# Filling the second input half of every big stage by eight SBUF-to-SBUF transfers instead of eight ScalarE copies

**Profiler page.** How to read it: one execution, slowest core, us unless ns; L and a number is a source line. 1 busy time by engine, 2 the same in 40 slices (tenths; PEclk the granted TensorE clock), 3 DMA queues, 4 the chain that set the end, 5 groups by cost and what they waited for, 6 DMA issues and landing times.

```text
span 1017.6 us, 16305 instructions
## 1 busy us (share of the span) xinstructions
PE 1010.9 (99%) x4796; PEld 345.9 (34%) x4796; DVE 923.6 (91%) x524; ACT 744.9 (73%) x1256; POOL 888.1 (87%) x225
## 2 busy tenths in 40 slices
PE   9999999999999999999999999999999999999998
PEld 3333433333333333333333333333333333333334
DVE  6899998999989999899989989899898998999986
ACT  4777777777777768778687687786777767777772
POOL 5998979789797897978979788897989979899695
PEclk9999999999999999999999999999999999999999
DMA  9999394793938939298483975919669195792500
GB/s 221 233 230 228 82 226 103 165 222 77 232 80 186 211 87 230 59 205 191 110 188 81 227 169 129 232 37 227 147 153 223 43 228 125 173 203 66 125 0 8
DMA packets 66878, 156.75 MB, mean 154 GB/s; under 512 B 27776, under 2 KB 28160, under 8 KB 66816
## 3 DMA queue, kind: packets, MB, share of 16 engines
q1 hardware_dynamic: 65824, 154.72, 68.0%
q10 hardware_dynamic: 992, 1.44, 0.7%
HBM read 154.53 MB, written 1.57 MB: 153 GB/s over the span
## 4 chain that ended last, share of the span: by engine, by line
PE 96%; DMA 2%; SPq 2%; DVE 1%; issue 0%; ACT 0%
PE acc L772 67%; PE last_two L772 26%; DMA x0rot<-xt 2%; SPq L264 1%; PE acc L846 1%; PE xk L811 1%; PE acc L811 1%; DVE zv L479 0%; SPq L281 0%; SPq L257 0%; DVE sums L547 0%; SPq L287 0%; ACT act_sb L733 0%; DVE rows L449 0%; PE xk L846 0%
## 5 line engine op out<-in xcount | busy, mean ns | idle before, releaser
L404 POOL TENSOR_TENSOR zp<-x0rot,half 128x2048 f32<-128x2048 f32 x192 | 871.6, 4576 | 113.0 <-ACT half L599 105.7
L479 DVE TENSOR_TENSOR zv<-x0rot,xk 128x2048 f32<-128x2048 f32 x316 | 709.8, 2280 | 74.6 <-ACT xk L599 58.7
L772 PE MATMUL acc<-zv,w_sb 128*64 128x512 f32 x2120 | 552.3, 592 | 0.2 <-DVE zv L479 0.2
L772 PE MATMUL acc<-zp,w_sb 128*64 128x512 f32 x1128 | 347.0, 593 | 0.0
L599 ACT COPY half<-act_sb 32x512 f32<-32x512 f32 x504 | 310.6, 616 | 9.6 <-issue 2.4
L772 PEld LDWEIGHTS acc<-zv,w_sb 128*64 128x64 f32 x2120 | 178.5, 137 | 354.3 <-issue 335.8
L599 ACT COPY xk<-act_sb 32x512 f32<-32x512 f32 x504 | 292.6, 580 | 6.4
L772 PE MATMUL last_two<-zv,w_sb 128*64 128x512 f32 x880 | 224.8, 592 | 0.7 <-DVE zv L479 0.7
L479 DVE TENSOR_TENSOR zv<-x0rot,last_two 128x2048 f32<-128x2048 f32 x64 | 146.0, 2281 | 0.0
L772 PEld LDWEIGHTS acc<-zp,w_sb 128*64 128x64 f32 x1128 | 105.6, 137 | 107.8 <-issue 104.5
L772 PEld LDWEIGHTS last_two<-zv,w_sb 128*64 128x64 f32 x880 | 71.9, 137 | 144.5 <-issue 135.9
(11 more groups left out here) (54 smaller groups left out, 133.1 us busy)
## 6 DMA issues: line engine op xcount, KB each, us to landing
x0rot<-xt SPq DMA_DIRECT2D x374, 256.0 KB, 8.3
x0rot<-xt SPq DMA_DIRECT2D x256, 128.0 KB, 8.6
x0rep<-xt SPq DMA_DIRECT2D x124, 128.0 KB, 2.8
xj<-xt SPq DMA_DIRECT2D x64, 64.0 KB, 4.9
out<-rows SPq DMA_DIRECT2D x124, 12.0 KB, 8.5
w_sb<-w SPq DMA_DIRECT2D x2, 512.0 KB, 15.4
x0rep<-xt ACTq DMA_DIRECT2D x4, 128.0 KB, 3.9
x0rot<-xt ACTq DMA_DIRECT2D x2, 256.0 KB, 10.9
```

The source lines that it names most:

```text
L404: i = nc.gpsimd.tensor_tensor(zp[:, z % NZP].rearrange("p a c -> p (a c)").rearrange("p (a c) -> p a c", a=na), x0rot[:, slot, a0:a0 + na, ...
L479: i = nc.vector.tensor_tensor(zv[:, z % NZV].rearrange("p a c -> p (a c)").rearrange("p (a c) -> p a c", a=na), x0rot[:, slot, a:a + na, c ...
L772: last = [nc.tensor.matmul(out[K * blk:K * blk + K, :], lhsT, rhs[blk], start=first, stop=end) for blk in range(2)]
```

**Old kernel.**

| what | value |
|---|---|
| time, median of 3 (lowest to highest) | 1019.43 us (1018.97 to 1019.65) |
| the profiled execution's own time | 1019.42 us |
| its span from the first to the last instruction | 1017.6 us |
| busy TensorE / VectorE / GpSimd / ScalarE | 99% / 91% / 87% / 73% |
| share of TensorE in the chain that ended last | 96% |
| granted TensorE clock | 1.00 |
| 504 ScalarE copies into `half1` | 310.6 us busy, 616 ns each |
| 504 ScalarE copies into `xk0` | 292.6 us busy, 580 ns each |
| GpSimd's products: busy, idle before them for `half1` | 871.6 us, 105.7 us |
| TensorE's weight loads, idle for GpSimd's products | 3.3 us in 9 waits |
| bytes moved by DMA, share of 16 engines in SyncE's queue | 156.75 MB, 68.0% |

**Reference program.**

```python
x0 = embeddings                       # (2048, 32, 16), float32
xk = x0
for W in (W0, W1, W2):                # (32, 32, 64), (32, 64, 64), (32, 64, 64)
    xk = relu(einsum('bmd,bhd,mhk->bkd', x0, xk, W))
    outs.append(sum(xk, axis=2))
return concatenate(outs, axis=1)      # (2048, 192)
```

**Change tried.** The eight ScalarE copies that fill `half1` in every big stage but the first are replaced by eight transfers from `act_sb` to `half1`, 32 partitions x 512 float32 (64 KB) each, issued from ScalarE's own DMA queue after the same waits. They count on a semaphore of their own, 16 each; who reads `half1` (GpSimd and the copy to `xk1`) and the ReLU that overwrites the source wait for it. The first fill, in the first period, stays as it was.

```diff
+        def half1_made(eng, w, o):
+
+            if w.tc == 0 and o == 0:
+                eng.wait_ge(half1_ready, 1)
+            else:
+                eng.wait_ge(half1_landed, w.n(4 * 16 * 8, 16 * 8 * o))
...
-                pool.wait_ge(half1_ready, w.n(4, o + 1))
+                half1_made(pool, w, o)
...
-                    act.wait_ge(half1_ready, w.n(4, big_ord(kr) + 1))
+                    half1_made(act, w, big_ord(kr))
...
-                fill(half1[:, o % 2, :], parity, 1).then_inc(half1_ready, 1)
+                for blk in range(2):
+                    for q in range(Q):
+                        act.dma_start(half1[32 * q:32 * q + 32, o % 2, BLK * blk:BLK * blk + BLK],
+                                      act_sb[K * blk + 32:K * blk + K, parity, :]).then_inc(half1_landed, 16)
...
-                act.wait_ge(half1_ready, w.n(4, o + 1))
+                half1_made(act, w, o)
```

More of the change, by code:

```diff
@@ L227, in build @@
         act_summed = [sem(f"act_summed{i}") for i in range(2)]
-        left_done = sem("left_done")
+        left_done, half1_landed = sem("left_done"), sem("half1_landed")
         rows_turned, rows_free = sem("rows_turned"), sem("rows_free")
```

**Predicted.** TensorE was taken to bound the kernel; 0.6 us of new wait in about 30 stages, some 18 us, and little at the start, on top of the time before gave 1038 us, with a range of 1018 to 1085 us.

**Effect.** The edit cost 10.5% of the run time.

The changed kernel takes 1125.65 us (median of 4 runs, 1122.61 to 1131.31) against 1019.2 us before: the ratio is 1.105, with a 95% interval of 1.103 to 1.107. Its profiled span is 1120.8 us, 103.2 us longer than before.

The account below looks back on a forecast made before the run.

Parts of the forecast that it names:

- a fill in a burst: Filling `half1` by transfers during a load burst: estimated 7 to 11 us, 8.4 us taken for stages 4 and 5.
- Nothing that ScalarE saves can shorten the steady part: Steady part: TensorE is busy 99% of the span, so time saved on ScalarE cannot shorten it.
- A slack of 7.8 us: Stage 4: `half1` may land some 7.8 us after its fill begins and cost nothing; stage 5 has the same shape.
- some microseconds more: Stages 1 and 3: a small stage more gives their fills some microseconds more room.
- Eight issues of 0.43 us, 3.4 us on ScalarE: Issuing on ScalarE: 3.4 us replaces 5.0 us of copies, so `xk0` starts only about 1.6 us earlier.
- A fill between bursts takes 6 us: Filling `half1` between loads: estimated 6 us from the first issue.
- Which stages wait: Stages 4 and 5, about 30 in all, were each to wait 0.6 us more, some 18 us.

**Why the prediction was wrong.**

The main cause: the transfers that fill `half1` are issued while SyncE's queue keeps the same 16 DMA engines busy with bursts of input loads, and they land late behind those. In a burst `half1` is whole about 14 us after its fill begins, where ScalarE's copies took 5.0 us; GpSimd starts late, and TensorE, busy 99% of the time before, stands still 77.7 us in 29 waits for a product of GpSimd, nearly always the first of a stage. With the loads of `x0rot` left out from the fourth pair on, and the transfers as they are, the kernel took 1026.5 us instead of 1125.7, and TensorE did not stand still at all from 90 us to 980 us.

The prediction, 1038 us with a range of 1018 to 1085 us, had the right sign and the right path (`half1` late for the product that opens a stage); the term for a fill in a burst was far too small, the stages that it hit were not those forecast, and a term was missing.

- "Nothing that ScalarE saves can shorten the steady part": held. Without loads the changed kernel is still no faster than before.
- A slack of 7.8 us from the begin of stage 4's fill to a whole `half1`: held where no stage was held up. Without loads a fill took 6.6 us, its first product was ready 1.7 us before TensorE opened stage 4, and nothing was lost, so the slack was about 8 us. Stages 1 and 3 were given "some microseconds more"; stage 3's fill, 13.9 us, made TensorE wait 2.9 us, so its slack was about 11 us, as said. But the slack was taken as fixed, and it was not. With stage 3 held up, stage 4's fill began 1.3 us before stage 3 opened, where it had begun 1.3 us after it, and the fill of 14.2 us cost only 2.2 us: a slack of 12.0 us.
- Eight issues of 0.43 us, 3.4 us on ScalarE: wrong. An issue of this transfer took 0.61 us (median 612 ns, with loads and without), 0.63 us with the gap to the next, so ScalarE was held 5.0 us as by the copies, and `xk0` started no earlier. The 0.43 us had been read from loads out of HBM. By itself this cost nothing: without the loads, and with the same issues, TensorE did not wait in the steady part.
- A fill between bursts takes 6 us: nearly so, 6.6 to 6.9 us.
- A fill in a burst takes 7 to 11 us, 8.4 us taken for the sum: this is the step that failed. Measured: 13.9 and 14.2 us. The estimate came from six loads that ScalarE's queue issues near the start of the kernel, and it names no time in which that queue gets no service at all. The trace has 5.3 us without a single packet of that queue after its first issue, while SyncE's queue moved 1.23 MB at 104% of the engines. With a quarter of the bytes in each transfer, and as many packets, the fill still took 13.2 us and the kernel 1106 us. So the wait is mostly one for the loads and not for the transfers' own bytes: in the 14.0 us of the fill the engines moved 2.83 MB of loads and 0.52 MB of its own. That the order of issue decides this, over both queues, fits these figures but was not tested by itself. The Trainium skill, in the page "DMA: Bandwidth & Descriptors", section "Queues, rings and completion order", says that each DMA engine serves the queues that have work in turn, a packet at a time. Once ScalarE's queue had begun, its packets did run beside the loads, 81 packets against 92 in 2 us; for the 5.3 us before that the traces differ from what such turns would give if the transfers stood in the engines' queues by then, and the measurement decides.
- Which stages wait: the sum took stages 4 and 5 and gave stages 1 and 3 nothing. This missed too. Of the 29 waits 15 open stage 3, 12 stage 4 and none of these 27 stage 5. The timeline of the kernel before, from 500 us, shows below what the sum left out at stage 3: its fill follows straight behind the last issue of a burst (499.86 + 8.18 = 508.04), whose loads take a median of more than 8 us to land. Stage 5's fill began 8.6 us behind the last issue of the burst in the changed kernel (527.30 against 518.74) and GpSimd did not wait for it; that the delay of stages 3 and 4 moved it there is argued, not tested. The number of waits, 29 with about 30 forecast, came out by luck, in other stages; the size was 2.7 us on average against 0.6 us. With the fixed slack of 7.8 us, fills of 14 us would even have given over 6 us for each wait.

```profile
499.86 8.18 SPq L264 DMA_DIRECT2D x0rot<-xt  x16
...
508.23 5.01 ACT L599 COPY half<-act_sb 32x512 f32<-32x512 f32 x8
```

- Missing from the sum: TensorE's clock. Behind a wait of 2.9 us the granted clock was 0.50 and eight matmul records took 3.3 us, not 1.9 us. Over the run the mean granted clock was 0.982, where it had been 1.00: an estimate of at most about 20 us. Only 10 of the 29 waits were followed by longer records.

The account of the one profile closes: 77.7 us of waits and 25.3 us more busy time of TensorE, the lowered clock included, are 103.0 us; the span grew by 103.2 us.

The same page of the Trainium skill, section "Issuing engines are not separate DMA queues", says that transfers issued by another engine run on the same 16 DMA engines and that only issue time is saved, which is usually small relative to the transfer. The first part agrees with the runs: the loads of the one queue held up the transfers of the other. Here the issue time was not small: 504 issues of 0.61 us are 308 us of ScalarE, against 310.6 us of the copies that they replaced.

**What to carry to other kernels.**

In this kernel a transfer on the path from one stage to the next was priced by the loads under way in the DMA engines more than by its own size (2.83 MB of loads beside 0.52 MB of its own in a fill of 14 us). Look at the timeline for the load bursts that stand when such a transfer is issued, and add their remaining bytes to its time. A mean DMA share (68% before) hides that: what matters is whether the engines are full at that moment. A copy by an engine with idle time, slow as it looks (eight copies of 32 partitions), kept its time whatever the queues did: 616 ns each with the loads and 616 ns without. Before it is moved, count the issue time on the same engine too, for this form of transfer. And a slack read from a kernel in which nothing waits is not a constant: a stage that opens late gives the next fill more room.

**What the runs showed of the hardware that was not expected.**

- ScalarE's queue can be without any service for over 5 us while SyncE's queue is full (509.94 to 515.2 us: 380 packets against none), and with a quarter of the bytes no packet of it moved for over 5 us either (499.55 to 505.0 us of that run). Which part of the machine holds the transfers back, the making of the transfers' descriptors or the engines themselves, stays open.
- An issue of a 64 KB transfer from SBUF to SBUF held ScalarE for 0.61 us, with loads running or not, and with 16 KB too; an issue of a 128 KB load had taken 0.43 us.
- The length of a wait did not decide whether TensorE's clock fell. A gap of 2.9 us at 511.23 was followed by a granted clock of 0.50; the next wait, 2.19 us at 528.70, was followed by records of the usual length at a clock of 1.00. Elsewhere in the run a wait of 3.54 us left the records as they were, and one of 2.24 us was followed by records of nearly twice the length. What decides stays open.

```profile
802.67 1.94 PE L782 MATMUL last_two<-zp,w_sb 128*64 128x512 f32 x8 [3.54 <-POOL zp L411]
...
940.58 3.63 PE L782 MATMUL last_two<-zp,w_sb 128*64 128x512 f32 x8 [2.24 <-POOL zp L411]
```
